# Weaving the last block's chain into the first message tiles of a two-layer graph network

**Trace summary.** How to read it: one execution, slowest core, us unless ns; L and a number is a source line. 1 busy time by engine, 2 the same in 40 slices (tenths; PEclk the granted TensorE clock), 3 DMA queues, 4 the chain that set the end, 5 groups by cost and what they waited for, 6 DMA issues and landing times.

```text
span 801.3 us, 36742 instructions
## 1 busy us (share of the span) xinstructions
PE 707.5 (88%) x15918; PEld 593.3 (74%) x15918; DVE 532.6 (66%) x859; ACT 495.5 (62%) x813; POOL 211.6 (26%) x187
## 2 busy tenths in 40 slices
PE   1787998989898989773999999999999999999862
PEld 1566777777767777543988988988888888888652
DVE  5554353454444353547789888988988988894297
ACT  1322445354545454415788988988998898898241
POOL 6220300304040404050133233233233323322231
PEclk9976998999999899866899999999999999999996
DMA  8998999999999999100000000000000000000022
GB/s 282 335 369 281 361 371 361 333 374 367 365 370 376 327 350 380 67 12 2 4 1 0 0 0 0 0 0 0 0 0 0 0 0 0 0 1 3 2 76 85
DMA packets 70494, 117.31 MB, mean 146 GB/s; under 512 B 8707, under 2 KB 15965, under 8 KB 70401
## 3 DMA queue, kind: packets, MB, share of 16 engines
q1 hardware_dynamic: 68849, 114.65, 40.4%
q0 software_dynamic: 1568, 1.61, 0.7%
HBM read 113.03 MB, written 4.03 MB: 146 GB/s over the span
## 4 chain that ended last, share of the span: by engine, by line
PE 76%; DVE 10%; DMA 4%; issue 3%; SPq 2%; ACT 2%; POOL 1%; DVEq 0%; POOLq 0%; ACTq 0%
PE psC L351 34%; PE psB L1229 12%; PE psB L322 11%; DMA ring<-in_edge_attr 4%; PE psC L1244 3%; PE psC L1300 2%; PE psC L1245 2%; PE psB L1291 2%; PE psB L1293 2%; PE psB L1232 2%; SPq L418 2%; DVE zn L1197 1%; DVE stats L1187 1%; DVE zn L842 1%; ACT xn L687 1%
## 5 line engine op out<-in xcount | busy, mean ns | idle before, releaser
L333 ACT ACTIVATE acc<-psB 128x784 f16<-128x784 f32 x392 | 311.7, 825 | 40.3 <-PE psB L322 37.5
L351 PE MATMUL psC<-acc 64*128 64x256 f16 x4802 | 325.7, 271 | 0.0
L297 DVE TENSOR_TENSOR ring<-zn,lo_iota 128x8192 bf16<-128x8192 bf16 x49 | 218.7, 4464 | 39.4 <-PE psB L322 38.8
L351 PEld LDWEIGHTS psC<-acc 64*128 64x128 f16 x4802 | 218.3, 95 | 19.4 <-issue 0.2
L374 POOL TENSOR_TENSOR sources<-sources 128x128 f32<-128x128 f32 x49 | 90.5, 1846 | 269.3 <-DVE sources L369 269.3
L640 ACT ACTIVATE onehot<-hot 128x512 f32<-128x512 bf16 x101 | 67.9, 673 | 145.9 <-DVE hot L868 145.8
L322 PE MATMUL psB<-index,ring 64*128 64x49 bf16 x6272 | 145.6, 185 | 11.0 <-ACT acc L333 6.8
L322 PEld LDWEIGHTS psB<-index,ring 64*128 64x128 bf16 x6272 | 132.7, 95 | 29.5 <-ACT acc L333 13.1
L1229 PE MATMUL psB<-ring,onehot 128*32 128x128 f32 x3232 | 124.1, 299 | 19.3 <-issue 15.6
L881 DVE TENSOR_TENSOR acc<-acc,psC 128x140 f32 x101 | 30.4, 301 | 161.8 <-PE psC L1245 158.0
L1229 PEld LDWEIGHTS psB<-ring,onehot 128*32 128x32 f32 x3232 | 92.5, 119 | 41.7 <-issue 31.9
(11 more groups left out here) (164 smaller groups left out, 619.0 us busy)
## 6 DMA issues: line engine op xcount, KB each, us to landing
ring<-in_edge_attr SPq DMA_DIRECT2D x404, 256.0 KB
out_rows<-zn SPq DMA_DIRECT2D x6, 448.0 KB
src_pad<-in_src SPq DMA_DIRECT2D x1, 805.5 KB
sources<-src_pad,start_i POOLq DMA_INDIRECT x49
zn<-in_dst SPq DMA_DIRECT2D x1, 768.0 KB
w1a_s<-in_L_gnn_W SPq DMA_DIRECT2D x1, 384.0 KB, 3.5
out_rows<-zn SPq DMA_DIRECT2D x1, 384.0 KB
w2a_s<-in_L_gnn_W SPq DMA_DIRECT2D x1, 128.0 KB, 3.2
```

The costliest lines, as they stand in the source:

```text
L297: nc.vector.tensor_tensor(out=lo_hot[:, tb, :, :, :], in0=tile_of(slot, t)[:, 0:PAIRS].rearrange("p (g q) -> p g q", q=Q).unsqueeze(2).to_ ...
L333: nc.scalar.activation(counts16[:, tb, :, 2 * GP * g:2 * GP * (g + 1)].rearrange("p h (k n) -> p h k n", n=2), psB[g % 2][:, :, 0:GP * TIL ...
L351: last = nc.tensor.matmul(psC[2 * tb + r][:, 0:2 * D], counts16[half, tb, h, :], x16[half, h, :, :].rearrange("p a f -> p (a f)"), start=( ...
```

**Old kernel.**

| What | Value |
|---|---|
| median of 3 runs | 798.11 us (796.07 to 799.16) |
| profiled execution | 803.45 us, span 801.3 us |
| busy: PE / DVE / ACT / POOL | 707.5 / 532.6 / 495.5 / 211.6 us |
| last edge unit added to the sums | 332.4 us |
| DVE starts the one-hot operand of tile 2 | 380.2 us |
| layer 1's first add on DVE, last normalise ends | 757.3 us, 796.9 us |
| layer 1's layernorm on DVE, one block: moments, root (ACT), reciprocal | 0.59, 0.31, 0.21 us |

**Computes.**

```python
# layer 0: mean of edge features per destination, MLP on [x, mean, u], residual, layernorm
e_sum = segment_sum(edge_attr, dst, 6250)
e_agg = e_sum / maximum(count, 1)[:, None]
h = relu(concat([x, e_agg, u[batch]], 1) @ W1 + b1)          # 384 -> 256
x = layernorm(x + (h @ W2 + b2))                             # 256 -> 128
# layer 1: sum of neighbours' rows, two linear layers with folded batch norms, residual
agg = segment_sum(x[src], dst, 6250)
h = relu(bn1(((1 + eps) * x + agg) @ W1b + b1b))
h = bn2(h @ W2b + b2b)
x = layernorm(x + h + x)
```

**Change tried.** The two flags become one, read after the last block's count, and all the general code stands last in each engine's program. Tile 0's operands and build go ahead of the flag. The last block's transposes of x move into the edge stage, its products with x go ahead of its means, and its source slots (`split_sources`, `mask_half`, `spread_slots`, `copy_slots`) move into the bodies of tiles 0 to 3; the slots now use the banks of `tile_ps`. VectorE takes three of the seven normalised tiles of that block. The ring halves of `lo_hot` are swapped. In layer 1, six of seven tiles of each block are normalised on ScalarE, the results of the second matmul alternate between two pairs of banks, the residual is added in place in `xn` by GpSimd, and VectorE's order is woven over blocks.

```diff
+EARLY = 5
+LATE = 4
...
+            if is_number(t, 0) and steps[-1] == TILES - 1:
+                pe.wait_ge(L0["split_done"], NBLK)
+            if is_number(t, EARLY - 2) and steps[0] == 0:
+                pe.wait_ge(L0["slot_ready"], NBLK)
...
@@ vector @@
-            for u in range(UNITS, READY[-1] + 19):
-                layer0(u)
-
-            dve.wait_ge(missed_ready, 1)
-            missed = dve.value_load(flags_i[0:1, 0:1])
-            with dve.If(missed != 0):
...
             b = NBLK - 1
+            row_moments(L0, b - 1)
             count_degrees(L0, b)
+            row_scales(L0, b - 1)
+            edge_means(L0, b)
+            read_starts(L0, b)
...
+            tile_lo(dve, 0, 0)
+            tile_hi(dve, 0, 0)
+            low_part(L0, b - 1)
+            dve.wait_ge(L0["slot_ready"], NBLK - 1)
             dve.wait_ge(bad_mm, 1)
...
+            nc.vector.tensor_copy(flags_i[0:1, 0:1], bad_ps[0:1, 0:1]).then_inc(slow_ready, 1)
+            add_residual(L0, b)
+            row_stats(L0, b)
+            row_moments(L0, b)
+            row_scales(L0, b)
+            dve.wait_ge(L0["rstd_ready"], b + 1)
+            for t in range(LATE, BT):
+                last = nc.vector.tensor_scalar(xn[:, b * BT + t, :], yn[:, b % 2, t, :], rstd[:, t:t + 1],
+                                               shifted[:, t:t + 1], ALU.mult, ALU.add)
+            last.then_inc(L0["late_normed"], 1)
+            tile_lo(dve, 1, 1)
+            low_part(L0, b)
...
+            def second_add(b):
+                yb = yn[:, b % 2, :, :]
+                dve.wait_ge(L1["y_mm"], b + 1)
+                dve.wait_ge(L1["resid_ready"], b + 1)
+                if b >= 2:
+                    dve.wait_ge(L1["normed"], b - 1)
+                    dve.wait_ge(L1["late_normed"], b - 1)
...
+            def second_norms():
+                for b in range(NBLK):
+                    if b + 1 < NBLK:
+                        second_add(b + 1)
+                        second_stats(b + 1)
+                    second_scales(b)
+                    if b + 1 < NBLK:
+                        row_moments(L1, b + 1)
...
                 def body(t, tb):
-                    if is_tile(t + 1):
+                    if is_number(t, EARLY - 1):
+                        dve.wait_ge(L0["slot_ready"], NBLK)
+                    if is_tile(t + 1) and not is_number(t, 0):
                         tile_lo(dve, t + 1, 1 - tb)
                     if is_tile(t - 2):
                         tile_half(dve, t - 2, tb)
                     if is_tile(t + 1):
                         tile_hi(dve, t + 1, 1 - tb)
+                    if is_number(t, 0):
+                        split_sources(L0, NBLK - 1)
+                    for a in range(2):
+                        if is_number(t, 1 + a):
+                            mask_half(L0, NBLK - 1, a)
@@ scalar @@
+            def second_norms():
+                for b in range(NBLK):
+                    if b + 2 < NBLK:
+                        second_relu(b + 2)
+                    if b + 3 < NBLK:
+                        second_turn(b + 3)
+                    root(L1, b)
+                    act.wait_ge(L1["rstd_ready"], b + 1)
+                    for t in range(BT - 1):
+                        last = nc.scalar.activation(zn[:, b * BT + t, :], yn[:, b % 2, t, :], ACT.Identity,
+                                                    bias=shifted[:, t:t + 1], scale=rstd[:, t:t + 1])
+                    last.then_inc(L1["normed"], 1)
@@ tensor @@
+                    if is_number(t, 0):
+                        return
+                    if is_number(t, EARLY - 2):
+                        pe.wait_ge(half_ready, EARLY - 3)
+                        pe.wait_ge(sums_ready, EARLY - 3)
+                        spread_slots(L0, NBLK - 1)
```

More of the change, by code:

```diff
@@ L327, in tile_build, with tile_evacuate @@
                     also(g)
-        def tile_evacuate(act, t, tb):
+        def tile_evacuate(act, t, tb, groups=range(PAIRS // GP)):
             act.wait_ge(summed, t + 1)
-            for g in range(PAIRS // GP):
+            for g in groups:
                 act.wait_ge(built, 8 * t + g + 1 + 2 * 8)
@@ L384, in over_tiles @@
         def over_tiles(eng, body):
-            twos = (TILES - 4) // 2
-            for t in range(2):
-                body(t, t)
+            twos = (TILES - EARLY - 2) // 2
+            for t in range(EARLY):
+                body(t, t % 2)
             with eng.Fori(0, twos) as i:
                 for k in range(2):
-                    body(i * 2 + (2 + k), k)
-            for t in range(2 + 2 * twos, TILES):
+                    body(i * 2 + (EARLY + k), (EARLY + k) % 2)
+            for t in range(EARLY + 2 * twos, TILES):
                 body(t, t % 2)
@@ L460, in _ @@
                 load(u)
-            sp.wait_ge(missed_ready, 1)
-            missed = sp.value_load(flags_i[0:1, 0:1])
-            with sp.If(missed != 0):
+            sp.wait_ge(slow_ready, 1)
+            slow = sp.value_load(flags_i[0:1, 0:1])
+            with sp.If(slow != 0):
                 s = SW[0]
-                sp.wait_ge(L0["split_done"], NBLK - 1)
-                sp.dma_start(xn[:, 0:(NBLK - 1) * BT, :],
-                             x[0:(NBLK - 1) * BLK, :].rearrange("(t p) f -> p t f", p=P)).then_inc(x_again, 16)
+                sp.wait_ge(L0["split_done"], NBLK)
+                sp.dma_start(xn[:, 0:TILES - 1, :],
+                             x[0:(TILES - 1) * P, :].rearrange("(t p) f -> p t f", p=P)).then_inc(x_again, 16)
+                sp.dma_start(xn[0:TAIL, TILES - 1, :], x[(TILES - 1) * P:N, :]).then_inc(x_again, 16)
+                sp.wait_ge(built, 2 * 8 + 8)
+                sp.wait_ge(L0["h_mm"], 4 * NBLK)
+                sp.dma_start(left_i[:, 0:FULL, :],
+                             dst[0:FULL * GROUP].rearrange("(g p j) -> p g j", p=P, j=EPP)).then_inc(dst_again, 16)
+                for g in range(FULL, NG):
+                    sp.dma_start(left_i[:, g, :], dst[E - GROUP:E].rearrange("(p j) -> p j", j=EPP)
+                                 ).then_inc(dst_again, 16)
+                sp.wait_ge(lo_ready, 2)
                 sp.wait_ge(seg_mm, UNITS)
@@ L477, in _ @@
                     sp.dma_start(edges[:, 0, 0, :, :], last_edges).then_inc(s["rows"], 16)
[L478 to L484, removed]
+                sp.wait_ge(REDO["h_mm"], 4 * NBLK)
                 sp.dma_start(src_i[:, 0:FULL, :],
@@ L598, in _ @@
[L598 to L605, removed]
+            for b in range(NBLK):
+                load_sources(L0, b)
+                if b + 2 < NBLK:
+                    first_residual(L0, b + 2)
+            pool.wait_ge(slow_ready, 1)
@@ new lines, in _, with second_residual, body @@
+            slow = pool.value_load(flags_i[0:1, 0:1])
+            def second_residual(b):
+                nc.gpsimd.tensor_tensor(
+                    out=block_of(xn, b), in0=block_of(xn, b),
+                    in1=row_bc[:, 2, :].unsqueeze(1).to_broadcast([P, BT, D]), op=ALU.add
+                ).then_inc(L1["resid_ready"], 1)
+            with pool.If(slow == 0):
+                def body(t, tb):
+                    if is_number(t, TILES - 1):
+                        for b in range(2):
+                            second_residual(b)
+                    tile_z(pool, t, tb)
+                over_tiles(pool, body)
+                for b in range(2, NBLK):
+                    second_residual(b)
@@ new lines, in _ @@
+            with pool.If(slow != 0):
+                pool.wait_ge(left_copied, 1)
+                nc.gpsimd.memset(left[:, FULL + 1:NG, :], -1.0)
+                nc.gpsimd.affine_select(out=left[:, FULL, :], in_=left[:, FULL, :], compare_op=ALU.is_ge, fill=-1.0,
+                                        base=-REPEATS, pattern=[[1, EPP]], channel_multiplier=EPP
+                                        ).then_inc(left_masked, 1)
+                pool.wait_ge(x_again, 32)
+                for b in range(NBLK):
+                    if b >= 2:
+                        pool.wait_ge(REDO["normed"], b - 1)
+                    residual(REDO, b, 0)
@@ L620, in _ @@
                     pool.wait_ge(s["rows"], g * (16 * EPP) + 16 * EPP)
[L622 to L626, removed]
+                pool.wait_ge(general_z, TILES + ONE)
+                for b in range(NBLK):
+                    second_residual(b)
         @block.scalar
@@ L682, in root, with normalize @@
                 nc.scalar.activation(std[:, :], mv[:, :, 1], ACT.Sqrt, bias=eps_col[:, :]).then_inc(s["std_ready"], 1)
-            def normalize(s, b):
+            def normalize(s, b, tiles=BT):
                 act.wait_ge(s["rstd_ready"], b + 1)
-                for t in range(BT):
+                for t in range(tiles):
                     last = nc.scalar.activation(xn[:, b * BT + t, :], yn[:, b % 2, t, :], ACT.Identity,
@@ L707, in layer0 @@
                         relu(L0, b, 2 * k + 1)
+                b = behind(u, 9)
```

(152 more changed lines are left out.)

297 lines of the change are left out of this document (108 added, 189 removed).

**After the run.** The kernel now needs 1.1% less time.

The changed kernel takes 789.2 us (median of 4 runs, 784.6 to 793.6), the kernel before 798.6 us (4 runs, 796.1 to 799.6). The ratio is 0.989, with a 95% interval of 0.985 to 0.993: 6 to 12 us were gained.

A forecast was written before the change was run, and what follows sets the result against it. A serial chain was taken to bound the stretch from last edge unit to message tiles, TensorE the tiles between, VectorE the end blocks. 798.1 - 12 - 0.6 = 785.5 us, range 779.5 to 790.5.

The forecast's parts named there:

- The skip and the indices leave this path.: Between last edge unit and message tiles: the 2.86 us at the skipped slow path and the index wait until 361.4 us go.
- The dates of the chain: After the last edge unit: degrees counted about 336 us, means 340, last layernorm by 354, tile 1's second operand by 362.5.
- this term of the sum: At the start of the message tiles: tile 1 starts some 18 us earlier than before.
- What is given back at tile 3: TensorE waits at tile 3 for tile 1's half sum, behind tile 4's 4.42 us operand, then spreads slots: about 6.5 us.
- The 4 us of splitting and masking on VectorE: In tiles 0 to 2, splitting and masking the last block's slots add 4 us to VectorE.
- The forecast's way to the other side: Three-tile weave stalls TensorE at low clock, eats the 18 us, layer-1 cycle exceeds 5.65 us per block: 803 us; slower 0.02.
- The tail: At the kernel's end, where VectorE bounds each block with 5.65 us: 0.6 us gained likeliest.
- The ring's parts: Layer-1 blocks at the end: six ScalarE normalises (2.4 us), next add and statistics (2.6), scales (0.45), 5.5 us a block.
- 0 to 2 us there: At the kernel's end, in the layer-1 blocks: a gain of 0 to 2 us, 0.6 likeliest.
- The forecast put the first block at nothing: At the end's first layer-1 block: its early add is largely used up by waiting for ScalarE's relus.

**Why the prediction was right in its size and wrong in its reasons.**

785.5 us were predicted, with a range of 779.5 to 790.5; 789.2 us were measured, against 798.6 before. Point by point:

**The main cause.** The gain is made between the last edge unit and the fourth message tile. From the last unit's add until tile 3 is built the kernel before takes 70.9 us, the changed one 56.4 us. The largest part is that the last block's degrees are counted 2.2 us after the last unit's add instead of 10.2. Of these 8.0 us, 5.7 come from the order: the layernorm's end and the fp16 split of the block ahead of it (block 5) no longer stand in front. With only that order put back the count started 5.7 us later, the same stretch took 63.4 us, 7.0 more, and the kernel 796.7 us (10 runs), 0.2% under before. The forecast had the count's date right, about 336 us, but gave as reasons the skip, 2.86 us, and the indices; the order, which gives most of it, it does not name.

**"The skip and the indices leave this path."** Both left, but the forecast gave the gathered indices a share that they don't have. With the split and masks of the slots put back ahead of the last block's residual add, so that VectorE again waits 6.29 us for the gather, tile 3 is built only 2.0 us later, as the weave of that work into the tiles brings a stall. Without that stall the weave is worth 6.8 us (58.4 against 51.6, see below). The step over the unused slow path was priced rightly: with that code cut out of the kernel before, the stretch shrinks by 2.4 us, against a gap of 2.86 us in the trace. On control flow, the Trainium skill's Advanced Engine Details and Errata (Control Flow Timing) gives about 108 ns for a compare-and-branch; the gap here was 2.86 us, so most of it is not the branch instruction itself. In the changed kernel, whose unused code stands behind the used code, VectorE's work around its flag shows no such gap: tile 1's second operand follows the fp16 split at 357.11 us without idle time. These three, 7.0, 2.0 and 2.4 us, make 11.4 of 14.5 us, if pieces taken out of two different kernels may be added. The remaining 3 (the last block's shared normalise, the early products with x, tile 0 ahead of the flag) weren't taken apart.

**The dates of the chain.** Count at 336, means at 340, layernorm by 354, tile 1's operands by 362.5 us were forecast; 335.6, 338.5, 352.6 and 358.9 us were measured. Tile 1's second operand starts 21.4 us earlier than before (357.1 for 378.5), where 18 were forecast: this term of the sum was too small by 3 us.

**What is given back at tile 3.** The forecast was 6.5 us for TensorE's wait for tile 1's half sum and the spread, and with it 18 less 6.5, about 12 us, for the stretch. The trace has 5.17 us of waiting and 0.93 us of spread, 6.1 together, and from tile 1's second operand to tile 3's build 32.7 us for 26.1 before, so 6.6 are given back. The 4 us of splitting and masking on VectorE, which the forecast names and leaves out of its sum, cost nothing there: TensorE works without a gap from 358.99 to 374.96 us. With the half sum taken ahead of tile 4's operand, in that body alone, the wait fell to 0.80 us, the stretch took 51.6 us instead of 56.4, and the kernel 782.1 us. So the give-back is real, and 4.8 us of it are needless. The forecast's way to the other side, a stall at the low clock and a longer ring in layer 1, came in part, but did not eat the gain.

**The tail**, from tile 47's half sum to the end of the span. A gain of 0.6 us was forecast. The ring's parts were seen rightly, its 5.5 us a block were a little short: six normalises on ScalarE (2.42 us), then the add that waits for their buffer (1.16), the statistics (1.46), the scales (0.4), 5.66 us a block in the trace, for 5.65 before. The failed step is "0 to 2 us there": the tail took 61.3 us, against 60.4 and 58.7 us in the two traces of the old code. Against the second of these the first normalise starts 3.6 us later (22.2 us for 18.6 after tile 47's half sum), the way from there to the last one is 2.4 us shorter (31.5 for 33.9), the last one is 0.5 us longer and the stretch behind it 0.9. The forecast put the first block at nothing, as its early add is used up by waiting for ScalarE's relus. It is more than used up: the root that block 0 needs ran on ScalarE only at 745.84 us, 11.8 us after the moments were ready, and 1.85 us more went in a collision of VectorE with GpSimd (told in the last section). With all normalises on VectorE in the new order the tail took 58.3 us and the kernel 785.4 us. So the move to ScalarE costs 3.0 us: 0.36 us a block over five blocks makes 1.8, 0.5 for the last block's normalise (2.41 for 1.89 us), and 0.8 between the last normalise and the end of the span (5.3 for 4.4 us). Why that last stretch is longer stays open. The new order of VectorE alone gives a block every 5.30 us for 5.65 before, 0.4 to 2.1 us over the whole tail, and ScalarE's share loses it again.

**Measured 9.4 us, traced 13.7.** In eight traces the last unit's add stands between 328.1 and 335.3 us; the medians of few runs carry that. The trace of before is of the longest run of that kernel (803.45 us against a median of 798.6) and has a longer tail than the other trace of that code: the first layer-1 product after the last tile takes 3.25 us there and 1.77 us in the run of that kernel without the slow path, whose tail is 58.7 us. With that the traced gain is about 12 us, the upper end of the interval. What is left may be a cost ahead of the last add. If everything behind it takes what the traces have (a tail of 58.7 us for the old code), the medians put the last add at an estimated 330.5 and 330.7 us in the kernel before (26 runs) and in the one without its slow path (10), and at 331.0 to 334.6 us in the six sets of runs with the changed edge stage, 333.6 in the largest (10). The change moved the last block's transposes of x into that stage; no run puts them back, so this stays open.

**Size and luck.** That 789.2 lies near 785.5 us is in part luck. By the marks the first stretch gained 14.5 us for 12, the tail lost 0.9 to 2.7 for a gain of 0.6, and about 3 us that the forecast does not have seem to be lost ahead of both.

**What to carry to other kernels.**

Where a pipeline's last item can only start late, look first at what stands in front of its first step on each engine, here the end of the item before it; that order was worth 7.0 us, the elaborate weave of its slowest branch 2.0 us as built. When a piece is woven into the first tiles, follow each buffer that it borrows back to the instruction that frees it: one swap of two VectorE calls in one body was worth 4.8 us, and made the weave worth 6.8. Work moved to an idle engine gains nothing if two buffers tie it back to the engine it came from; add up the ring, not the engine. Here six of seven normalises on ScalarE cost 3.0 us.

**What the hardware showed that I had not expected.**

A 128x7 operation on VectorE took 2.02 us instead of 0.17. VectorE's timeline (first fence) and GpSimd's (second) in the changed kernel:

```profile
746.41 2.02 DVE L1005 SCALAR_TENSOR_TENSOR shifted<-mv,rstd 128x7 f32<-128x7 f32 x1
...
753.93 0.17 DVE L1005 SCALAR_TENSOR_TENSOR shifted<-mv,rstd 128x7 f32<-128x7 f32 x1
```

```profile
738.16 10.25 POOL L614 TENSOR_TENSOR xn<-xn,row_bc 128x896 f32<-128x896 f32 x5
```

The slow one ends at 748.43 us, when GpSimd's row of five residuals ends (738.16 + 10.25 = 748.41). The adds at 742.71 us, which read one operand from PSUM, kept their 1.15 us beside the same GpSimd work. By the Trainium skill's SBUF — State Buffer (SBUF: two separate sides), a VectorE operation with two SBUF inputs and a GpSimd operation that reads SBUF exclude each other for a whole instruction; the trace agrees, with 2.02 against 0.17 us. Nearly 2 us of the first normalise's delay come from residuals that GpSimd now makes in one go, and the run with the normalises on VectorE has the same 2.02 us.

TensorE's granted clock mattered for short stretches: after waits of 5.17 and 5.35 us the same groups of products took 1.49 us instead of 0.78 and 2.44 us instead of 1.67. The 1.49 us are at the lower of its two levels, 1.2 GHz, the 0.78 at 2.4; the group of 2.44 us ran at the lower level in part. From 375 to 390 us the mean granted clock was 0.77 in the changed kernel and 1.00 in the run with the half sum first, where TensorE waited only 0.80 us. The kernel before paid this too: TensorE waited 5.93 us for the degrees, its granted clock was 0.50 from 340 to 345 us, and pairs of the last block's 448-wide products took 1.70 us from 352 us on and 0.92 from 356 us on. In the changed kernel the clock was 1.00 from 335 to 350 us, so a part of the gain at the last block's start is clock. A wait there is paid once as a wait and again in what follows.
